# Attention with narrow key blocks packed side by side in one score bank

## The edit

Key blocks of a block of queries are now grouped into packs whose widths add up to at most 512. A full block keeps its 8 wide key blocks as rounds of their own (they go in pairs) and packs the other 8 as (8, 9, 15), (10, 11, 12), (13, 14): 11 rounds. The right half block has 7 rounds, the left half 3; all blocks together 43 rounds where there were 72. A round writes the pieces of a head next to each other in its bank, masks each diagonal piece, and takes one exponential for the bank. The value and sum products are still made piece by piece. The units of a block are sorted by key chunk. The work that hung on k now hangs on the place of a round in its block, filler follows `keep_pace`, and the reload of a key chunk waits for the last round that holds one of its key blocks.

```diff
     def units_of(b):
-        return max_units(b, *blocks[b]) + [("t", b)]
+        return sorted(max_units(b, *blocks[b]), key=lambda u: u[5]) + [("t", b)]
 
...
-    steps = [(b, k) for b in range(NB) for k in range(blocks[b][2] // OWN_ROWS)]
-    first_step = [steps.index((b, 0)) for b in range(NB)]
-    last_step = [first_step[b] + blocks[b][2] // OWN_ROWS - 1 for b in range(NB)]
+    def first_column(b, k):
+        return max(blocks[b][1], k * OWN_ROWS)
+
+    def width(b, k):
+        return blocks[b][2] - first_column(b, k)
+
+    def pairs_in(b, k):
+
+        return blocks[b][2] - blocks[b][1] == OWN and k < BLOCKS // 2
+
+    def packs_of(b):
+
+        left = list(range(blocks[b][2] // OWN_ROWS))
+        packs = [[k] for k in left if pairs_in(b, k)]
+        left = left[len(packs):]
+        while left:
+            pack, room = [], OWN
+            for k in list(left):
+                if width(b, k) <= room:
+                    pack.append(k)
+                    left.remove(k)
+                    room -= width(b, k)
+            packs.append(pack)
+        return packs
+
+    steps = [(b, pack) for b in range(NB) for pack in packs_of(b)]
+    first_step = [min(n for n, (a, _) in enumerate(steps) if a == b) for b in range(NB)]
+    last_step = [max(n for n, (a, _) in enumerate(steps) if a == b) for b in range(NB)]
+
...
+    def place(n):
+
+        return n - first_step[steps[n][0]]
+
+    def pieces(n):
+
+        b, pack = steps[n]
+        at, out = 0, []
+        for k in pack:
+            out.append((k, first_column(b, k), at))
+            at += width(b, k)
+        return out
+
+    def total(n):
+        b, pack = steps[n]
+        return sum(width(b, k) for k in pack)
+
+    def diagonals(n):
+
+        b = steps[n][0]
+        return [at for k, off, at in pieces(n) if k * OWN_ROWS >= blocks[b][1]]
+
...
+    def released(b, c):
+
+        return 1 + max(n for n in range(first_step[b], last_step[b] + 1)
+                       if any(k // CT == c for k in steps[n][1]))
+
+    closing = [n for n in range(len(steps)) if in_pair(n) and steps[n][1][0] % 2]
...
-        work = [blocks[b][2] - offset(n) + 100 for n in own[:-lead]]
+        work = [total(n) + 100 for n in own[:-lead]]
...
-                    nc.scalar.activation(probs[n % PROBS][:, h, off:end], ps_s[(HG * n + h) % SCORE_BANKS][:, off:end],
+                    nc.scalar.activation(probs[n % PROBS][:, h, 0:total(n)], ps_s[(HG * n + h) % SCORE_BANKS][:, 0:total(n)],
                                          ACT.Exp, scale=SCALE).then_inc(exp_done, 1)
...
-                if b == last_block[2] + 1 and 2 * KD <= k < 3 * KD:
-                    i = k - 2 * KD
-                    act.wait_ge(w1_loaded, 16 * KD)
-                    nc.scalar.activation(in_parts(late.w1_hi[:, i, :]), in_values(v_all, 2, i), ACT.Copy).then_inc(w1_hi_done, 1)
...
-                mm = pe.matmul(ps[:, off:end], ks[g % 2][0:MROWS, k // CT, h, k % CT * P:(k % CT + 1) * P],
-                               qs[g % 3][0:MROWS, h, off:end], start=True, stop=not diagonal(n))
-                if not diagonal(n):
+                for k, off, at in pieces(n):
+                    mm = pe.matmul(ps[:, at:at + end - off], ks[g % 2][0:MROWS, k // CT, h, k % CT * P:(k % CT + 1) * P],
+                                   qs[g % 3][0:MROWS, h, off:end], start=(at == 0), stop=at not in diagonals(n),
+                                   skip_group_check=len(pieces(n)) > 1)
+                if not diagonals(n):
                     mm.then_inc(s_done, 1)
 
             def hide(n):
 
-                off = offset(n)
                 for h in range(HG):
-                    pe.matmul(ps_s[h][:, off:off + OWN_ROWS], ident_h[:, :], causal[:, :], start=False, stop=True)\
-                      .then_inc(s_done, 1)
+                    for at in diagonals(n):
+                        mm = pe.matmul(ps_s[h][:, at:at + OWN_ROWS], ident_h[:, :], causal[:, :], start=False, stop=True,
+                                       skip_group_check=len(pieces(n)) > 1)
+                    mm.then_inc(s_done, 1)
 
             def weigh(n, between=()):
-                b, k = steps[n]
-                off, end = offset(n), blocks[b][2]
-                g = blocks[b][0]
+                b = steps[n][0]
+                g, end = blocks[b][0], blocks[b][2]
                 pe.wait_ge(exp_done, HG * (n + 1))
-                if k == 0 and b:
+                if place(n) == 0 and b:
 
                     pe.wait_ge(o_taken, b)
-                if b and k == (1 if in_pair(n) else 0):
+                if b and place(n) == (1 if in_pair(n) else 0):
                     pe.wait_ge(sum_turned, b)
-                last = n == last_step[b]
-                for h in range(HG):
-                    mm = pe.matmul(ps_o[h * DH:(h + 1) * DH, off:end], v_all[:, k, g * P + h * DH:g * P + (h + 1) * DH],
-                                   probs[n % PROBS][:, h, off:end], start=(k == 0), stop=last)
+                for k, off, at in pieces(n):
+                    last = n == last_step[b] and at == pieces(n)[-1][2]
+                    for h in range(HG):
+                        mm = pe.matmul(ps_o[h * DH:(h + 1) * DH, off:end], v_all[:, k, g * P + h * DH:g * P + (h + 1) * DH],
+                                       probs[n % PROBS][:, h, at:at + end - off], start=(k == 0), stop=last)
                 if between:
                     unit(between[0])
                 if n in pair_number:
                     off = offset(n - 1)
                     for h in range(HG):
                         mm = pe.matmul(ps_sum[h * DH:(h + 1) * DH, off:end], ones[:, :], pair[:, h, off:end],
-                                       start=(k == 1), stop=last)
+                                       start=(place(n) == 1), stop=False)
                 elif not in_pair(n):
-                    for h in range(HG):
-                        mm = pe.matmul(ps_sum[h * DH:(h + 1) * DH, off:end], ones[:, :], probs[n % PROBS][:, h, off:end],
-                                       start=(k == 0), stop=last)
+                    for k, off, at in pieces(n):
+                        last = n == last_step[b] and at == pieces(n)[-1][2]
+                        for h in range(HG):
+                            mm = pe.matmul(ps_sum[h * DH:(h + 1) * DH, off:end], ones[:, :],
+                                           probs[n % PROBS][:, h, at:at + end - off], start=(k == 0), stop=last)
                 mm.then_inc(pv_done, 1)
 
...
-                b, k = steps[n]
-                narrow = b == NB - 2 and blocks[b][2] - offset(n) <= P
+                b = steps[n][0]
+                narrow = b == NB - 2 and total(n) <= 2 * P
                 if narrow or b == NB - 1:
                     pe.wait_ge(unit_free, len(units) - 1)
                     keep_streaming(ps_m[len(units) % RING], 2 if narrow else 1)
...
-                if diagonal(n):
+                if diagonals(n):
                     hide(n)
```

More of the change, by code:

```diff
@@ L1039, in units_of @@
     def units_of(b):
-        return max_units(b, *blocks[b]) + [("t", b)]
+        return sorted(max_units(b, *blocks[b]), key=lambda u: u[5]) + [("t", b)]
     units = [u for b in range(1, NB) for u in units_of(b)]
     number = {u: i for i, u in enumerate(units)}
-    steps = [(b, k) for b in range(NB) for k in range(blocks[b][2] // OWN_ROWS)]
-    first_step = [steps.index((b, 0)) for b in range(NB)]
-    last_step = [first_step[b] + blocks[b][2] // OWN_ROWS - 1 for b in range(NB)]
-    def offset(n):
-        b, k = steps[n]
-        return max(blocks[b][1], k * OWN_ROWS)
@@ L1054, in diagonal @@
-    def diagonal(n):
-        b, k = steps[n]
[L1056 to L1065, removed]
+    def first_column(b, k):
[4 more added lines that the diff above has]
+        return blocks[b][2] - blocks[b][1] == OWN and k < BLOCKS // 2
@@ new lines, in diagonals, with in_pair @@
+    def diagonals(n):
+        b = steps[n][0]
+        return [at for k, off, at in pieces(n) if k * OWN_ROWS >= blocks[b][1]]
+    def in_pair(n):
+        b, pack = steps[n]
+        return pairs_in(b, pack[0])
+    def offset(n):
+        return first_column(steps[n][0], steps[n][1][0])
+    def released(b, c):
+        return 1 + max(n for n in range(first_step[b], last_step[b] + 1)
+                       if any(k // CT == c for k in steps[n][1]))
+    closing = [n for n in range(len(steps)) if in_pair(n) and steps[n][1][0] % 2]
@@ L1205, in _ @@
                     load_q(g + 2)
-                for c in range(QT):
-                    if c == QT // 2 and b + 1 < NB:
+                for i, c in enumerate(sorted(range(QT), key=lambda c: released(b, c) if reload else c)):
+                    if i == QT // 2 and b + 1 < NB:
                         stack_max(b + 1)
                     if reload:
-                        sp.wait_ge(pv_done, first_step[b] + (c + 1) * CT)
+                        sp.wait_ge(pv_done, released(b, c))
```

(44 more changed lines are left out.)

## The program it belongs to

```python
h = layernorm(x, gamma1, beta1)
Q, K, V = ...                       # (B, 16, 2048, 32)
scores = jnp.einsum('bhqd,bhkd->bhqk', Q, K) / np.sqrt(D_HEAD)
causal = jnp.tril(jnp.ones((T, T), dtype=bool))
scores = jnp.where(causal, scores, -jnp.inf)
attn = jax.nn.softmax(scores, axis=-1)
ctx = jnp.einsum('bhqk,bhkd->bhqd', attn, V)
```

## Baseline

| | us |
|---|---|
| median of 3 executions | 508.42 (508.02 to 510.19) |
| span of the profiled execution, slowest core (core 4) | 502.3 |
| TensorE busy in it | 461.5 (92%) |
| VectorE busy | 281.5 (56%) |
| ScalarE busy | 196.7 (39%) |
| GpSimd busy | 199.5 (40%) |
| attention, 213 to 390 us: TensorE / VectorE / ScalarE busy | 169.1 / 99.2 / 90.0 of 177 |

### Profiler output for the unedited kernel

One profiled execution on the slowest core, in us unless ns is written; L12 is line 12 of the kernel. 1 busy time (PEld: TensorE's weight loads), 2 busy tenths in 40 slices (PEclk: granted clock), 3 DMA queues, 4 the chain that ended last, 5 costly groups with the idle time before them and its releaser, 6 DMA issues. The chain is left out here.

```text
span 502.3 us, 7962 instructions; the slowest of 8 cores (494.7 to 502.3 us)
## 1 busy us (share of the span) xinstructions
PE 461.5 (92%) x3066; PEld 335.5 (67%) x3066; DVE 281.5 (56%) x572; ACT 196.7 (39%) x449; POOL 199.5 (40%) x179
## 2 busy tenths in 40 slices
PE   6669799999988999989998999989999969999996
PEld 6538477687667878644573565457677857888884
DVE  2568195395493069696667656535601657743443
ACT  2212614324214563044443445555654353422310
POOL 1450842703515332035304823650821367547400
PEclk9958998998999999999998997999999999999999
DMA  7943066084087299680348434501200623313002
GB/s 188 329 144 103 1 143 213 1 173 184 1 138 175 80 241 210 191 187 22 65 107 169 104 65 91 121 1 32 76 4 1 192 65 125 104 45 84 0 1 84
DMA packets 35145, 53.51 MB, mean 107 GB/s; under 512 B 3088, under 2 KB 12432, under 8 KB 35104
## 3 DMA queue, kind: packets, MB, share of 16 engines
q1 hardware_dynamic: 35040, 52.91, 41.1%
q0 software_dynamic: 32, 0.07, 0.1%
q10 hardware_dynamic: 34, 0.02, 0.0%
HBM read 40.27 MB, written 12.58 MB: 105 GB/s over the span
## 5 line engine op out<-in xcount | busy, mean ns | idle before, releaser
L1282 ACT ACTIVATE probs<-ps_s 128x256 f32<-128x256 f32 (+15 forms) x288 | 83.9, 379 | 100.7 <-PE ps_s L1420 97.2
L1411 PEld LDWEIGHTS ps_s<-q_stack,k_stack 98*128 98x128 f32 x288 | 48.8, 191 | 23.6 <-ACT probs L1282 17.8
L1411 PE MATMUL ps_s<-q_stack,k_stack 98*128 98x256 f32 (+15 forms) x288 | 64.3, 315 | 0.3 <-ACT probs L1282 0.3
L1316 DVE TENSOR_REDUCE mpart<-ps_m 128x1 f32<-128x512 f32 x72 | 47.9, 689 | 25.4 <-PE ps_m L109 25.2
L109 PE MATMUL ps_m<-k_stack,q_stack 96*128 96x512 f32 x120 | 54.4, 459 | 5.6 <-DVE mpart L1316 3.2
L1652 POOL TENSOR_TENSOR w_lo<-w_stage,w_hi 128x512 fp32r<-128x512 f32 x28 | 42.4, 1535 | 30.8 <-ACT w_hi L1677 30.8
L1255 POOL TENSOR_TENSOR pair<-probs 128x480 f32<-128x480 f32 (+3 forms) x48 | 47.2, 1013 | 4.5 <-ACT probs L1282 4.5
L1319 DVE CUSTOM_DVE_ANT_0 junk_b<-ps_m,mask_keys 128x512 bf16<-128x512 f32 x48 | 32.4, 690 | 26.3 <-PE ps_m L109 25.4
L1435 PE MATMUL ps_o<-probs,v_all 128*32 128x256 f32 (+15 forms) x576 | 46.0, 392 | 0.2 <-ACT o_sb L1271 0.2
L109 PEld LDWEIGHTS ps_m<-k_stack,q_stack 96*128 96x128 f32 x120 | 22.9, 193 | 28.1 <-DVE mpart L1316 16.1
L1251 POOL COPY pair<-probs 128x128 f32<-128x128 f32 x12 | 3.5, 291 | 76.8 <-ACT probs L1282 52.5
(11 more groups left out here) (243 smaller groups left out, 1029.1 us busy)
## 6 DMA issues: line engine op xcount, KB each, us to landing
k_stack<-k_scratch SPq DMA_DIRECT2D x48, 256.0 KB, 6.3
k_scratch<-qk_out SPq DMA_DIRECT2D x16, 512.0 KB, 9.2
w_stage<-in_w SPq DMA_DIRECT2D x28, 256.0 KB, 3.0
xtf<-in_xt SPq DMA_DIRECT2D x4, 1024.0 KB, 8.1
xn<-in_x SPq DMA_DIRECT2D x4, 1024.0 KB, 12.3
q_stack<-q_scratch SPq DMA_DIRECT2D x12, 256.0 KB, 7.1
q_scratch<-qk_out SPq DMA_DIRECT2D x4, 512.0 KB, 11.8
nrm<-in_wk SPq DMA_DIRECT2D x1, 1024.0 KB, 15.3
```

What stands on the lines that cost most here:

```text
L1282: nc.scalar.activation(probs[n % PROBS][:, h, off:end], ps_s[(HG * n + h) % SCORE_BANKS][:, off:end], ACT.Exp, scale=SCALE).then_inc(exp_d ...
L1316: nc.vector.tensor_reduce(out, ps[:, :], AX.X, ALU.max).then_inc(unit_free, 1)
L1411: mm = pe.matmul(ps[:, off:end], ks[g % 2][0:MROWS, k // CT, h, k % CT * P:(k % CT + 1) * P], qs[g % 3][0:MROWS, h, off:end], start=True, ...
```

## Expected

The prediction took TensorE to bound the attention, with VectorE close to even in the wide rounds. Filler -3.4, fewer block changes -0.5 and stall +1.5 gave -2.4 us, about 506.0 us, between 502.0 and 511.0.

## Measured

The kernel now needs 1.0% more time.

The change made the kernel slower: the ratio to the kernel before is 1.0101 (95% interval 1.0068 to 1.0133), and the medians of 20 executions each are 514.43 us after and 507.54 us before. Some executions of any kernel are slower because some cores run at a lower granted clock; the ratio leaves them out, and since the profiled execution of the changed kernel is one of them (core 1 took 517.6 us, the others 500.9 to 508.6 us), core 5 is read here, beside core 5 of the kernel before.

The account below looks back on a forecast made before the run.

Parts of the forecast that it names:

- off the path: Packed rounds: removing 116 of 288 exponentials and 29 of 72 rounds saves no time, since ScalarE waits for TensorE there.
- 11 filler products: Right half block and last block: fewer rounds need fewer fillers, 3 x 0.57 + 5 x 0.34 = 3.4 us saved.
- fewer changes of block: On TensorE's path: scores wait less often for the exponentials before them, which may give 0.5 us more.
- the price of crowding: First seven rounds of full blocks: 34 row-maximum units instead of about 26; 1.5 us of stall in all.
- stays just inside: First seven rounds: VectorE needs 23.5 us for 34 units, beside turning sums, within TensorE's 28.8 us.
- 0.5 us of stall a block: Three blocks: units three and four in a row meet a two-bank score ring, adding 1.5 us in all.
- 2.2 us of unit work: First seven rounds: eight more units at about 0.28 us on TensorE, 26.6 to 28.8 us, given back in narrow rounds.
- The rival: Wide rounds: VectorE paces, missing filler lowers the clock, some 2 us a block, 511.5 us; slower by over 0.5%: chance 0.17.

## Review

### Why the prediction was wrong

The forecast was 506.0 us, between 502 and 511, faster by a little; the kernel came out 1.0% slower (ratio 1.0101, interval 1.0068 to 1.0133; medians 514.43 and 507.54 us).

**The main cause.** The row maxima of the next block (the "units": one score product of 96x512 and one maximum on VectorE each) were crowded into seven rounds of each full block instead of ten, and these seven rounds came to run at VectorE's pace and in part at half of TensorE's clock. From a block's first exponential to that of its eighth round (the wide rounds) the three full blocks took 33.4, 32.2 and 25.9 us, where they had taken 24.9, 26.5 and 20.9 us: 19.2 us lost. The rounds behind them (the late rounds) gained 9.4 us, and the two half blocks 6.4 us. With nothing changed but the place of the units, spread over nine rounds, the wide rounds took 24.8, 28.6 and 21.4 us.

**The full blocks are the loss, the half blocks the gain.** With packs in the half blocks alone the kernel ran at 0.979 of the time before (0.9691 to 0.9889), and its attention took 161.5 us; with packs in all blocks it took 175.5 us, where the kernel before took 170.6 us. The 14 us between the first two have two parts. One is a stop at two block boundaries: with the transfer of the next block's maxima put ahead of the reload of the second key chunk the attention took 168.0 us, 7.5 us less. The other 6.5 us are what the packed full blocks still cost with that edit: wide rounds that are 19.8 us longer in sum (35.0, 31.6 and 23.9 us against 24.9, 24.9 and 20.9), late rounds that are 14.2 us shorter, and 1.3 us in the half blocks, for which no reason was sought.

**Half right: what is off the path.** The forecast put the 116 exponentials and 29 rounds saved at nothing, since ScalarE waits for TensorE. ScalarE does wait in both kernels. But with packs and the early transfer the late rounds of the first block took 14.0 us against 19.5 us before, and the nine unit products that they had given up account for 3.1 us of this at most (0.34 us each). So some 2 us a block came from fewer rounds, which had a term of nothing. TensorE's loads of score weights waited for exponentials 47 times in the kernel before, 18.8 us in all on core 5, and 14 times, 6.7 us, after the change. Such loads overlap with products, so this is not time lost one for one, and the gain was not tested alone.

**Undersized: the half blocks.** The forecast took 3.4 us for 11 filler products and 0.5 us for fewer changes of block, 3.9 us together. The half blocks went from 42.0 to 35.6 us, 6.4 us. The fillers cost what was said (0.57 us for a pair, 0.34 us for one); the other 3.0 us were not tested alone. In the kernel before, four score products of 224 columns took 0.87 us from start to start behind a short round, and those of 160 columns 0.41 us two rounds later, so waits of wide scores for the exponentials of the round before are a likely part.

**The step that failed: the price of crowding.** The forecast saw that seven rounds would have to carry 34 units instead of some 26, and reckoned that VectorE "stays just inside", with 0.5 us of stall a block (it speaks of the two banks of the score ring; the two banks are those of the units). It took the second block's count for all, and averaged over seven rounds. The first block's seven rounds carry 38 units instead of 29, and as the units are given out by width, its first three rounds get six each, and behind two banks each takes 0.69 us of VectorE. TensorE then idles in small gaps, and the granted clock falls to 0.50. The first block's wide rounds grew by 8.5 us, where 2.2 us of unit work and 0.5 us of stall had been forecast; the wide rounds of the second and third block grew by 5.7 and 5.0 us. With maxima over half of the columns and the early transfer the first block's took 26.8 us on every core, at the full clock; the kernel before with the same short maxima took 23.2 us. In the second block that cut brought them only from 31.6 to 31.4 us. There the turning of the last block's sums (two transposes, a reciprocal and a copy on VectorE) held the unit banks in the third round, for 3.2 us on VectorE with a wait of 1.72 us on TensorE, against 2.5 and 0.61 us in the kernel before with short maxima. So the price is shown with its mechanism for the first block; for the other two it is shown that the place of the units sets most of it, and how much of it is VectorE's pace, the turning or the clock stays open.

**Missing from the sum: the queue of SyncE.** No term stood for the order of its transfers. The maxima wait behind a chunk reload that waits for the products of key block 7. With packed rounds these come six key blocks later instead of two: the maxima were ready at 247.9 us and left at 255.0 us, and TensorE stood still for 2.15 us at the boundary. With the order changed the late rounds of the first two blocks fell from 16.6 and 16.1 us to 14.0 us each. The diff showed the changed release; what it holds back was not followed.

**The rival.** The sentence on the other side had VectorE pace the wide rounds and the missing filler let the clock fall, 2 us a block, 511.5 us. (Its own terms give 510.5 us if the 2 us take the place of the stall, and 512 us on top of it.) Its first half was the right mechanism and too small. Its second half had the place wrong: where filler went missing, in the half blocks, the clock stayed at 1.00, as it did from 345 us to the end on core 5. It fell in the wide rounds, behind runs of units with small gaps between them, and behind the stop at the boundary, and it stayed at 1.00 in the first block on all eight cores once the maxima were short. The Trainium skill, TensorE: Matmul & The Clock Gate, "Part 1: The HAM clock gate", says that the array's clock is gated by how busy the array has been lately and knows a state of 1.2 and one of 2.4 GHz. The trace agrees: it shows 0.50 and 1.00 there.

**Moving the load is not enough.** With the units spread over nine rounds the wide rounds of the first block went back to 24.8 us on five of eight cores (29.7 to 31.3 us on the other three), but the turning of the maxima then waited for VectorE in a packed round and the late rounds took 24.8 us: ratio 1.0106 (1.0047 to 1.0166), and 1.0131 (1.0078 to 1.0184) with the early transfer as well. What remains open is a place for the units that avoids both.

### What to carry to other kernels

When rounds are merged, everything that is counted in rounds changes its length: the lag of products, the release of buffers, the share of side work. Follow each such count to what waits behind it, above all transfers that stand in one queue in program order; here one reordered transfer was worth 7.5 us of the attention, 4.7 us of them in the rounds just ahead of the boundaries. And judge side work by its densest round and by the banks it passes through, not by the mean over a stage. Where a change has separable parts, as the half blocks here, they may have opposite signs: the part alone gave 0.979. And an edit that shortens one operation can shift others: with short maxima in the kernel before, 4.1 of the 6.0 us came in one block, where a copy that the edit does not touch took 0.68 instead of 1.49 us.

### What the runs showed of the hardware

Small waits of TensorE cost a second time. In the first block after the change TensorE counted as busy for 4.21 of 5 us, with gaps of 0.2 us before the units, and then ran at a granted clock of 0.50 to 0.60 for some 10 us (core 5); in the kernel before, 4.35 and 4.42 of 5 us in like stretches kept 1.00. The moment varies from core to core in one execution: the first round of 512 columns took 4.1 to 5.5 us on the eight cores of the changed kernel and 2.9 us on each of them before. A stop of 2.15 us was followed by 0.66 over the next 5 us. Whether the clock falls behind one and the same wait differs from core to core. In the second block of the kernel before TensorE waited 2.0 us at the unit banks on every core; five cores lost clock behind it (down to between 0.57 and 0.78 over 4 us) and took 26.5 us for the wide rounds, three kept 1.00 and took 25.0 us. With a wait of 0.9 us in the same round (packs in the half blocks only) it was four and four, 25.7 and 24.2 us; with 0.61 us (short maxima in the kernel before) no core lost it.

One and the same VectorE instruction can differ by a factor of three between kernels. The copy of 128x512 values in the turning of the sums, in the third round of the second block, took 0.43 us with packs in the half blocks only, 0.68 us with short maxima in the kernel before, 0.87 us in the changed kernel, 1.15 us with the units spread, 1.42 us with short maxima and the early transfer, and 1.50 us in the kernel before, each the same on all eight cores to 0.05 us. GpSimd was adding pairs at the same time in these kernels; what sets the length was not tested.
